# Plain float32 instead of split products for output weights, keys, values and weighted values; the last mixture all split

**Trace summary.** How to read it: one execution, slowest core, us unless ns; L and a number is a source line. 1 busy time by engine, 2 the same in 40 slices (tenths; PEclk the granted TensorE clock), 3 DMA queues, 4 the chain that set the end, 5 groups by cost and what they waited for, 6 DMA issues and landing times.

```text
span 253.9 us, 3791 instructions; the slowest of 8 cores (250.6 to 253.9 us)
## 1 busy us (share of the span) xinstructions
PE 214.3 (84%) x1231; PEld 170.3 (67%) x1231; DVE 172.3 (68%) x393; ACT 148.7 (59%) x366; POOL 108.3 (43%) x91
## 2 busy tenths in 40 slices
PE   1896987899399889985989896799978787999995
PEld 0553766698285677764868675698967655777784
DVE  2733789857638746486779999778893546576562
ACT  2417793346455887824247875568884655666821
POOL 6110042004423877922725995576854300504500
PEclk9999999999859999587999999799997999999999
DMA  3899994203867020001003941335220189940000
GB/s 73 250 230 343 340 331 143 83 0 98 208 192 250 0 85 0 3 0 66 19 0 112 279 171 20 106 124 155 96 96 31 42 271 289 350 166 0 1 3 21
DMA packets 8995, 32.03 MB, mean 126 GB/s; under 512 B 2320, under 2 KB 2832, under 8 KB 8976
## 3 DMA queue, kind: packets, MB, share of 16 engines
q1 hardware_dynamic: 8976, 31.79, 40.1%
HBM read 31.66 MB, written 0.13 MB: 125 GB/s over the span
## 4 chain that ended last, share of the span: by engine, by line
PE 49%; DVE 18%; ACT 9%; issue 8%; POOL 7%; DMA 5%; SPq 2%; ACTq 0%; DVEq 0%
PE banks L637 29%; DMA w_raw<-in_weights 5%; DVE w_raw_r L1026 5%; ACT w_hi L420 4%; PE banks L694 3%; POOL w_raw_r L344 3%; PE banks L916 2%; PE banks L711 2%; PE banks L829 2%; PE banks L719 2%; ACT work_r L409 2%; POOL work L393 2%; POOL work L368 2%; PE banks L645 1%; PE banks L641 1%
## 5 line engine op out<-in xcount | busy, mean ns | idle before, releaser
L344 POOL TENSOR_TENSOR w_raw_r<-w_raw,w_hi 128x512 fp32r<-128x512 f32 (+4 forms) x30 | 46.4, 1547 | 24.1 <-ACT w_hi L420 24.0
L420 ACT ACTIVATE w_hi<-w_raw 128x768 fp32r<-128x768 f32 (+4 forms) x49 | 46.0, 942 | 0.5 <-DMA w_raw<-in_weights 0.5
L409 ACT ACTIVATE work_r<-banks 128x512 fp32r<-128x512 f32 (+1 forms) x53 | 30.6, 587 | 24.0 <-PE banks L916 11.3
L1026 DVE TENSOR_TENSOR w_raw_r<-w_raw,w_hi 128x768 fp32r<-128x768 f32 (+2 forms) x27 | 35.3, 1319 | 2.2 <-ACT w_hi L420 1.9
L637 PE MATMUL banks<-work_r 128*128 128x256 f32 (+1 forms) x144 | 28.9, 338 | 2.9 <-issue 2.0
L474 ACT ACTIVATE silu_out<-banks 128x256 f32<-128x256 f32 (+1 forms) x33 | 12.4, 380 | 29.0 <-PE banks L637 19.7
L337 POOL TENSOR_TENSOR st<-st,neg_half 128x1 f32<-128x1 f32 (+1 forms) x14 | 7.9, 569 | 49.8 <-DVE st L991 49.8
L637 PEld LDWEIGHTS banks<-work_r 128*128 128x128 f32 x144 | 22.8, 193 | 5.5 <-issue 2.4
L1125 DVE SCALAR_TENSOR_TENSOR hidden<-silu_out,wexp,banks 128x128 f32<-128x128 f32 x48 | 14.5, 344 | 15.7 <-ACT silu_out L474 15.4
L393 POOL TENSOR_TENSOR work<-work 128x512 f32<-128x512 f32 x16 | 17.6, 1106 | 10.2 <-DVE work L1338 10.2
L637 PE MATMUL banks<-w_hi,work_r 128*128 128x256 f32 x80 | 17.9, 307 | 4.1 <-DVE work_r L1269 2.4
(11 more groups left out here) (213 smaller groups left out, 583.2 us busy)
## 6 DMA issues: line engine op xcount, KB each, us to landing
w_raw<-in_weights SPq DMA_DIRECT2D x18, 768.0 KB, 8.3
w_raw<-in_weights SPq DMA_DIRECT2D x20, 512.0 KB, 6.2
work<-in_weights SPq DMA_DIRECT2D x6, 768.0 KB, 13.5
w_raw<-in_weights SPq DMA_DIRECT2D x2, 384.0 KB, 15.3
tables<-in_tables SPq DMA_DIRECT2D x1, 576.0 KB, 15.8
on_all<-in_on_all SPq DMA_DIRECT2D x1, 404.0 KB, 11.4
x<-in_x SPq DMA_DIRECT2D x1, 256.0 KB, 4.4
work<-in_ctx SPq DMA_DIRECT2D x1, 128.0 KB, 2.1
```

What stands on the lines that cost most here:

```text
L344: ins = pool.tensor_tensor(part(j, 1)[:, c], raw_chunk(j)[:, c], f32(part(j, 0))[:, c], ALU.subtract)
L409: act.activation(dst, src, ACT.Copy, scale=scale).then_inc(done, 1)
L420: ins = act.activation(part(j, 0)[:, c], raw_chunk(j)[:, c], ACT.Copy)
L1026: ins = dve.tensor_tensor(part(j, 1)[:, c], raw_chunk(j)[:, c], f32(part(j, 0))[:, c], ALU.subtract)
```

**Starting point.**

| | us |
|---|---|
| median of 3 runs | 253.78 (253.14 to 254.24) |
| profiled execution, its own time | 255.71 |
| its span, slowest core (core 4) | 253.9 |
| spans of the other cores | 250.6 to 251.4 |
| PE busy | 214.3 (84%) |
| DVE busy | 172.3 (68%) |
| ACT busy | 148.7 (59%) |
| POOL busy | 108.3 (43%) |

**Reference program.**

```python
x = x + tanh(g_xattn[0]) * L0_xattn(ctx, layernorm(x))           # a gate of sigmoids
x = x + tanh(g_ffn[0]) * L0_ffn(layernorm(x))                    # dense 1024 + 8 experts, top 2
x = x + tanh(g_xattn[1]) * L1_xattn(layernorm(x), ctx)           # causal, 16 heads of 16, then @ Wout.T
x = x + tanh(g_ffn[1]) * L1_ffn(layernorm(x))

def L1_ffn(h0):                                                  # S=256, H=256, 32 heads of 128, 4 key heads
    h = rmsnorm(h0, ln1_w)
    q, k, v = rope(h @ Wq), rope(h @ Wk), h @ Wv
    o = softmax(causal(q @ k.T / sqrt(128))) @ v                 # 32 heads in 8 groups of four ("quads")
    x = h0 + o.reshape(S, 32 * 128) @ Wo
    t = rmsnorm(x, ln2_w)
    s = sigmoid(t @ Wr); w = top8_weights(s + bias)              # 32 experts
    moe = sum_e w[e] * ((silu(t @ Wg[e]) * (t @ Wu[e])) @ Wd[e])
    shared = silu(t @ Wsg) * (t @ Wsu) @ Wsd
    return x + moe + shared
```

**Change tried.**

- `o0` to `o7` (output weights of the self attention), `xo` (of the cross attention), `k`, `v`, `q0` and `q1` are not split any more; their products are plain float32. So are the weighted values of the self attention: its values, probabilities and outputs are kept in one float32 copy each.
- The four `moe1` chunks that were plain (3, 6, 9, 12) are split. In the last mixture a chunk is split four steps and not three ahead of its turn in the list, and two chunks, not one, between the self attention and the mixture.
- The splits of `q2` to `q5` move into the cross attention's slots, and the self attention's slots hold 7 splits and not 18.
- The product with `xo` of the core's own rows moves from a slot of the cross attention to its end, ahead of that of the other rows; keys and values of the self attention wait for their rows in another order.

```diff
-WHOLE = [CHUNK[k] for k in ("dense0", "dense1", "moe1_3", "moe1_6", "moe1_9", "moe1_12")]
+WHOLE = [CHUNK[k] for k in ["dense0", "dense1", "xo", "k", "v", "q0", "q1"] + [f"o{_i}" for _i in range(NQ)]]
...
-LO_POOL = [CHUNK[k] for k in (
-    "xkv", "xq", "xo", "k", "v", "q0", "q1", "q2", "q3", "q4", "o0", "q6", "o2", "o4", "o6", "shared", "moe1_1", "moe1_5",
-    "moe1_10", "moe1_14")]
+LO_POOL = [CHUNK[k] for k in ("xkv", "xq", "q2", "q3", "q4", "q5", "moe1_1", "moe1_3", "moe1_5", "moe1_8", "moe1_11", "moe1_14")]
...
-             13: "xq", 14: "xo"}
-X_SPLITS = {3: "k", 5: "v", 7: "q0", 9: "q1"}
-S_SPLITS = {1: "q4", 2: "q5", 3: "o0", 4: "q6", 5: "o1", 6: "q7", 7: "o2", 8: "o3", 9: "o4", 10: "o5", 11: "o6",
-            12: "o7", 13: "shared", 15: "moe1_0", 17: "moe1_1", 19: "moe1_2"}
-F1_SPLITS = {_i: f"moe1_{_i + 3}" for _i in range(2, E1 // 2 - 3)}
+             13: "xq"}
+X_SPLITS = {3: "q2", 5: "q3", 7: "q4", 9: "q5"}
+S_SPLITS = {1: "q6", 3: "q7", 5: "shared", 7: "moe1_0", 9: "moe1_1", 12: "moe1_2", 14: "moe1_3"}
+GAP_SPLITS = ("moe1_4", "moe1_5")
+F1_SPLITS = {_i: f"moe1_{_i + 4}" for _i in range(2, E1 // 2 - 4)}
...
-        xo_sum = [cf.take(2, P) for _ in range(2)]
+        xo_t = cf.take(MTX, S)
...
-        k_t, v_r = cr.pair(G, S), cr.pair(T, G * HD)
-        q_t, o_t = ([cr.pair(QUAD, P) for _ in range(2)] for _ in range(2))
-        prob_t = [cr.pair(T, QUAD, P) for _ in range(2)]
+        o_t = [cf.take(QUAD, P) for _ in range(2)]
+        prob_t = [cf.take(T, QUAD, P) for _ in range(2)]
+        v_r = cf.take(T, G * HD)
+        k_t = cr.pair(G, S)
+        q_t = [cr.pair(QUAD, P) for _ in range(2)]
...
-                if slot == X_OWN_OUT + 1:
-                    rstd(st[:, 1, own])
-                    rstd(st[:, 0, own])
                 for half in range(2):
                     split_lo(X_SPLITS.get(slot - half), (half,))
+            rstd(st[:, 1, own])
+            rstd(st[:, 0, own])
...
-            split_lo("q2")
             rope_add(ROPE.index("q0"))
-            split_lo("q3")
...
-                for i, t, b, _ in halves_at(slot):
-                    act.wait_ge(s["xosum"], i + 1)
-                    copy(xo_t[0][:, 2 * b:2 * b + 2, tokens(t)], xo_sum[b], s["xohi"])
                 split_hi(X_SPLITS.get(slot))
             def rows_of_self(t):
                 act.wait_ge(s["tr_norm"], 4 if t == OWN else 5)
-                gained_hi(xt_a, bank(SELF_ROWS[t]), GAIN_LN1, tokens(t))
+                gained_whole(bank(SELF_ROWS[t]), GAIN_LN1, tokens(t))
             rows_of_self(OWN)
-            split_hi("q2")
-            split_hi("q3")
+            gained_hi(xt_a, bank(SELF_ROWS[OWN]), GAIN_LN1, tokens(OWN))
...
-                copy(v_r[0][:, IN_ORDER[i], :], bank(2 + IN_ORDER[i]), s["v_hi"])
+                copy(v_r[:, IN_ORDER[i], :], bank(2 + IN_ORDER[i]), s["v_hi"])
...
-                copy(prob_t[p // 2 % 2][0][:, :, 2 * (p % 2):2 * (p % 2) + 2, :],
+                copy(prob_t[p // 2 % 2][:, :, 2 * (p % 2):2 * (p % 2) + 2, :],
...
-                    copy(o_t[q % 2][0], bank(values_bank(q)).rearrange("p (h c) -> p h c", h=QUAD), s["ohi"])
+                    copy(o_t[q % 2], bank(values_bank(q)).rearrange("p (h c) -> p h c", h=QUAD), s["ohi"])
...
-            split_hi("moe1_4")
+            split_hi(GAP_SPLITS[0])
             act.wait_ge(s["logits"], 2)
             act.activation(bank(6, E1, 2 * E1), bank(6, 0, E1), ACT.Sigmoid).then_inc(s["route_a"], 1)
-            act.wait_ge(s["xt_lo"], XT_MOE1)
-            gained_whole(bank(4), GAIN_LN2, P)
+            split_hi(GAP_SPLITS[1])
...
             def heads_out(t):
-                pe.wait_ge(s["xolo"], 2 if t == OWN else 2 * T)
-                wait_split(pe, "xo")
+                j = CHUNK["xo"]
+                wait_loaded(pe, j)
                 for m in range(MTX):
-                    last = product3(bank(X_OUT[t], 0, H), lambda l: xo_t[l][:, m, tokens(t)],
-                                    lambda r: part(CHUNK["xo"], r, m * H, (m + 1) * H), start=m == 0, stop=m == MTX - 1)
+                    if m % 2 == 0:
+                        pe.wait_ge(s["xosum"], m // 2 + (1 if t == OWN else 3))
+                    last = pe.matmul(bank(X_OUT[t], 0, H), xo_t[:, m, tokens(t)], raw_chunk(j)[:, m * H:(m + 1) * H],
+                                     start=m == 0, stop=m == MTX - 1, skip_group_check=True)
                 last.then_inc(s["xout"], 1)
             pe.wait_ge(s["mask_ready"], 1)
             for slot in range(X_SLOTS):
...
-                if slot == X_OWN_OUT:
-                    heads_out(OWN)
...
+            heads_out(OWN)
+            heads_out(1 - OWN)
             keep_busy(BUSY_SELF, 0)
-            heads_out(1 - OWN)
             rows_of_self(OWN)
             def keys(i):
                 j = CHUNK["k"]
-                wait_split(pe, j)
-                pe.wait_ge(s["xt_lo"], XT_SELF)
+                wait_loaded(pe, j)
+                pe.wait_ge(s["xt_whole"], 3 * KT)
                 for g in (2 * i, 2 * i + 1):
                     for k in range(KT):
                         c = (k * G + g) * HD
-                        last = product3(bank(ROPE_BANK[f"k{i}"], g % 2 * S, (g % 2 + 1) * S),
-                                        lambda l: part(j, l, c, c + HD), lambda r: xt_a[r][:, k, :], start=k == 0,
-                                        stop=k == KT - 1)
+                        last = pe.matmul(bank(ROPE_BANK[f"k{i}"], g % 2 * S, (g % 2 + 1) * S), raw_chunk(j)[:, c:c + HD],
+                                         xt_whole[:, k, :], start=k == 0, stop=k == KT - 1, skip_group_check=True)
                 last.then_inc(s["k_mm"], 1)
             def values(t):
                 j = CHUNK["v"]
-                wait_split(pe, j)
+                wait_loaded(pe, j)
+                pe.wait_ge(s["xt_whole"], (2 if t == OWN else 3) * KT)
                 w = G * HD
                 for k in range(KT):
-                    last = product3(bank(2 + t), lambda l: xt_a[l][:, k, t * P:(t + 1) * P],
-                                    lambda r: part(j, r, k * w, (k + 1) * w), start=k == 0, stop=k == KT - 1)
+                    last = pe.matmul(bank(2 + t), xt_whole[:, k, tokens(t)], raw_chunk(j)[:, k * w:(k + 1) * w],
+                                     start=k == 0, stop=k == KT - 1, skip_group_check=True)
                 last.then_inc(s["v_mm"], 1)
             def query_transposes(q):
                 u = ROPE.index(f"q{q}")
...
                 last.then_inc(s["q_tr"], 1)
             def queries(q):
                 j = CHUNK[f"q{q}"]
-                wait_split(pe, j)
+                if j in WHOLE:
+                    wait_loaded(pe, j)
+                    pe.wait_ge(s["xt_whole"], 2 * KT)
+                else:
+                    wait_split(pe, j)
+                    pe.wait_ge(s["xt_lo"], XT_SELF)
                 if q:
                     pe.wait_ge(s["rope_v"], 3 * (ROPE.index(f"q{q - 1}") + 1))
                 w = QUAD * HD
                 for k in range(KT):
+                    if j in WHOLE:
+                        last = pe.matmul(bank(6), xt_whole[:, k, tokens(OWN)], raw_chunk(j)[:, k * w:(k + 1) * w],
+                                         start=k == 0, stop=k == KT - 1, skip_group_check=True)
+                        continue
                     last = product3(bank(6), lambda l: xt_a[l][:, k, OWN * P:(OWN + 1) * P],
                                     lambda r: part(j, r, k * w, (k + 1) * w), start=k == 0, stop=k == KT - 1)
                 last.then_inc(s["q_mm"], 1)
-            keep_busy(BUSY_OTHER, 0)
+            queries(0)
             rows_of_self(1 - OWN)
-            pe.wait_ge(s["xt_lo"], XT_SELF - KT)
-            queries(0)
-            keys(0)
             pe.wait_ge(s["xplo"], len(X_UNITS))
             values(OWN)
+            keys(0)
             query_transposes(0)
             queries(1)
             values(1 - OWN)
             def probabilities_t(p):
                 pe.wait_ge(s["pn"], p + 1)
                 if p >= 2:
-                    pe.wait_ge(s["plo"], p - 1)
+                    pe.wait_ge(s["phi"], p - 1)
                 else:
-                    pe.wait_ge(s["v_lo"], T)
+                    pe.wait_ge(s["v_hi"], T)
                 for t in range(T):
                     for e in range(2):
                         last = pe.transpose(bank(2 + p % 2, (2 * t + e) * P, (2 * t + e + 1) * P),
...
                     last = pe.matmul(o, ident16[:, :], mask16[:, P:XB], start=False, stop=True, skip_group_check=True)
                 last.then_inc(s["sc"], 1)
             def weighted_values(q):
-                pe.wait_ge(s["plo"], 2 * q + 2)
+                pe.wait_ge(s["phi"], 2 * q + 2)
                 if 0 < q < NQ - 1:
-                    pe.wait_ge(s["olo"], q)
+                    pe.wait_ge(s["ohi"], q)
                 g = q * QUAD * G // NH
                 for t in range(T):
```

(73 more changed lines are left out.)

**Effect.** Change in run time: -1.5%.

The changed kernel takes 250.58 us (median), against 253.78 us before; the ratio is 0.9853, with a 95% interval of 0.9814 to 0.9892. It is 3.2 us or 1.5% faster; 6.3 us were forecast.

What follows compares the result with a forecast made beforehand. TensorE was taken to set the pace only in the self attention's middle, with VectorE and GpSimd loaded before it. 3 + 1 us added against 11 gone, rounded down to 6 us faster, gave 247.5 us, between 242.5 and 253.5.

Steps and rivals of the forecast that it cites:

- The mixture: Last mixture: four steps turned to split give back 2.0 us, less VectorE and ScalarE hold-up; counted as 1 us.
- The sign: Self attention, 136 to 159 us: VectorE was read as working 22.4 of 23 us, a load the change would lift.
- The last sum: Whole kernel: 3 + 1 us of added work on the path against 11 us gone, giving 6 us faster.
- rounded down for new waits: Whole kernel: the closing allowance for new waits, with which the sum was given as 6 us faster.
- The prices of a matmul: TensorE: 512-wide part 1.72 us plain against about 1.39 split; 0.33 us per head group for weighted values, 0.33 for output.
- The net 7 us of added work: TensorE: 5.3 us for eight head groups plus 2.6 us for other products, less 1 us from the mixture.
- the added passes would be hidden in part: Attentions: of net 7 us more TensorE work, only some 3 us falls where TensorE is already full.
- The places: Expected back: 5 us at the start of the self attention, 3 in its tail, 3 between the attentions.
- The reason given for the gain between them: Between the attentions: 3 us back because the own rows' output no longer interrupts the sums of the other rows.
- The rival: Self attention: waits come from its chain, not load; 7 us paid, 3 back, 257.5 us. Slower overall had chance 0.13.

**Why the prediction was right in direction and too large.**

**The main cause of the measured outcome: the change took low halves off VectorE, ScalarE and GpSimd in the attentions, which gained 8.0 us although TensorE had more to do, and lost 4.4 us in the last mixture (5.7 on the slowest core), where a GpSimd subtraction now blocks one of VectorE for its whole length.** With GpSimd filling zeros instead of reading and subtracting, the mixture took 44.75 us and not 50.1, and the whole kernel 244.0 us: the blocking costs up to 5.35 us. With GpSimd's instructions only cut into quarters, the same work, the mixture took 46.85 us and the kernel 246.91. With the last mixture put back as it was before and the attentions left as changed, the kernel took 245.24 us.

**The mixture was the step that failed.** The prediction counted 2.0 us of shorter TensorE steps and 1 us that busier VectorE and ScalarE would hold up, so a mixture 1 us shorter; it got 4.4 us longer. The rest of the step is near: without the collision the mixture is 0.95 us shorter than before. Only this difference is measured. By the starts in the trace of before a plain step takes 2.72 us and a split one 2.31, so four steps give an estimated 1.6 us, not 2.0, and the part held up would be some 0.7. What the step left out, a term put at nothing, was that VectorE's low halves of weights read both inputs from SBUF, as do GpSimd's, and that the two do not run side by side. In the last mixture of before each of VectorE's subtractions of 768 columns took 0.95 us, and GpSimd's three of 1536 columns held none of them up; with all chunks split, the fourth subtraction began 0.2 us behind GpSimd's and took 4.08 us instead of 0.95, and a later one 3.92. The expert's hidden rows, next in VectorE's queue, came late, and TensorE waited 4.3 us for them, where it had waited 0.2. On two of the eight cores the granted clock fell after the first of these stalls (to 0.69 on average over the next 5 us, on one of them) and the mixture took 51.4 and 51.6 us; one of the two is the slowest core. With GpSimd filling zeros the clock stayed at 1.00 and the mixture took 44.7 to 44.8 us on every core compared. The Trainium skill, in "SBUF — State Buffer", section "Who interferes with whom", says it so: a VectorE instruction with two SBUF inputs contends with a GpSimd instruction that reads SBUF, not with one that only writes, and the second to issue blocks until the first is done. The traces agree on both halves: 4.08 us under a GpSimd subtraction, which kept its own 3.49 us, and 0.95 us under a GpSimd memset.

**The sign was there before.** The prediction read VectorE's busy time in the self attention, 22.4 of 23 us, as work. In that trace one subtraction of 1024 columns took 4.69 us beside three instructions of GpSimd, where it takes 1.23 alone: 3.5 of the 22.4 us were blocked time, on the core that the page shows. It was the slowest core, and where it lost the time is this stretch: 55.1 us between the scores, 51.8 on the other seven. In the first mixture, which the change leaves as it is, a subtraction of 768 columns took 2.12 us beside one of GpSimd's.

**The last sum does not follow from its terms.** The 1 us of the mixture is a gain where the prediction adds up TensorE's work (5.3 + 2.6 - 1, about 7) and a cost in its last line (3 + 1 against 11). Taken as a gain throughout, the sum is 9 us and not 7; and "rounded down for new waits" took off 1 us that no row gives, so 6, and 6.3 in the figure of 247.5. The two slips brought the forecast nearer to what was measured, which is luck. A gain of 1.5%, less than the 2% from which a kernel counts as faster here, is the case of "same", to which the prediction gave 0.11 against 0.76 for faster.

**The prices of a matmul were right, the total was not seen.** A plain pair of 512-wide products was put at 1.72 us against 1.39 split, 0.33 us more per group of heads for the weighted values and as much for the output. In the changed trace a plain output product takes 1.73 us from start to start, and the records of the plain weighted values are as long as those of the plain 512-wide products before, 592 ns each. The net 7 us of added work do not show in TensorE's busy time, which went from 214.3 to 216.4 us on the pages and from 47.1 to 50.0 us between the scores; where the rest is was not looked for.

**That the added passes would be hidden in part, and more than paid, was right.** The forecast for the attentions was 3 us of added work on the path against 11 us gained, 8 net; they gained 8.0. With the weighted values split again, TensorE had an estimated 2.6 us less to do, and the self attention from its first scores to the last normalisation took 70.4 us instead of 68.3; with the outputs and their weights split again, 68.9. (The kernels took 253.14 and 251.47 us; part of that is the clock in the mixture.) VectorE was busy 45.7 of 51.8 us between the scores before and 32.9 of 51.4 after. Whether its load, its place in the chain or the blocking by GpSimd held TensorE up there was not separated: with the values split again four of its weight subtractions also took 0.7 to 0.8 us longer, beside GpSimd's instructions.

**The places were partly wrong, and that they add up to 8 is in part luck.** 5 us were expected at the start of the self attention, less the 3 us of added passes: 2 net. 0.5 us came between its first and last scores and 1.0 us ahead of them. 3 us were expected in the tail and 3.75 came. 3 us were expected between the attentions and 2.05 came, and 0.7 us came inside the cross attention, where none was expected. The reason given for the gain between them, that the own rows' output no longer interrupts the sums, was not it: with these rows put back where they stood the stretch grew by 0.2 us only. What is left as a candidate are the halves of sums and rows that are no longer made there; that was not tested alone. In all, runs account for 2.1 us (the halves of the weighted values), 0.6 us (those of the outputs) and 1.35 us (one subtraction in the tail) of the 8.0.

**The tail (last scores to last normalisation) is explained in part.** The trace of before has this on core 0: VectorE subtracts 1536 columns (L1026) between the last maximum and the last reciprocals (L1338), GpSimd's scaling waits for those, and TensorE waits 2.35 us for GpSimd.

```profile
184.81 2.31 DVE L1026 TENSOR_TENSOR w_raw_r<-w_raw,w_hi 128x1536 fp32r<-128x1536 f32 x1 [0.21 <-ACT w_hi L420]
187.04 0.21 DVE L1338 RECIPROCAL work<-work 128x2 f32<-128x2 f32 x2
...
187.27 2.04 POOL L393 TENSOR_TENSOR work<-work 128x512 f32<-128x512 f32 x2 [1.77 <-DVE work L1338]
...
188.37 0.65 PE L916 MATMUL banks<-ident,work 128*128 128x128 f32 x4 [2.35 <-POOL work L393]
```

```profile
186.00:189.00 3.00, 0.65 (x5) 0.42 (x4) 2.44 (x5) 0.70 (x2) 1.73 (x2) 1.00 0.79 262
189.00:196.00 7.00, 6.53 (x30) 5.52 (x30) 2.08 (x3) 4.16 (x5) 3.94 (x3) 0.76 0.00 0
```

TensorE was busy 0.65 of 3 us, and in the 7 us after it the granted clock was 0.76 on average: part of them at the lower of its two levels, 1.2 and not 2.4 GHz. In the changed kernel the tail has a clock of 1.00. The subtraction itself began 0.3 us behind one of GpSimd's of 1.02 us and took 2.31 us, where it takes 1.76 with GpSimd out of the way. Putting such a subtraction back in that slot, where it took 1.76 us, made the tail 1.35 us longer, with TensorE waiting 1.5 us and the clock still at 1.00. Moving the weight splits to the last slots but with GpSimd on this one, splitting the values, both together, and splitting the outputs left the tail between 16.3 and 17.0 us. So the slot is one part. The trace of before also has the blocking, the fall of the clock and a wait of 1.4 us for the low half of the last outputs (0.3 us with the outputs split again); that these make up the rest is not shown by a run.

**The rival did not happen.** It said that the waits in the self attention come from its chain of score, maximum, exponential and transpose and not from load, so that all 7 us are paid and only 3 come back, 257.5 us. The attentions gained 8.0 us, and restoring halves made them slower though it shortened the matmuls. A low half that TensorE waits for is a link of that chain as well as load (1.6 us of waits for those of the probabilities, with the values split again), so the runs refute the rival's price and do not separate the two reasons.

**What to carry to other kernels.**

When work moves between engines, look at what will run beside what, and not only at the sum of each: here VectorE's and GpSimd's subtractions, both with two SBUF operands, excluded each other for a whole instruction, and one of 3.5 us on the engine with time to spare stopped the other in the middle of its chain. If both must work, cut the slow one's instructions short (3.25 us back here). Before calling an engine full, compare each of its instructions with the shortest of the same shape: 4.69 us against 1.23 is waiting, though it counts as busy. Giving a nearly full TensorE products that are a quarter longer (1.72 us against 1.39) can still pay, if the splits that it saves hold TensorE up; put one part back to see which.

**What the runs showed of the hardware.**

- GpSimd's subtraction of 1536 columns takes 3.49 us where VectorE's does not hold it up, and 3.9 to 4.25 us where it does.
- Cutting it in four made the four together 4.65 us beside VectorE, and still brought 3.25 us.
- A GpSimd memset of the same 1536 columns takes 1.38 us and does not disturb a VectorE subtraction (0.95 us under it, 0.95 without).
- The blocked time counts in the trace as busy time of the blocked instruction (4.08 us for one of 0.95), and the chain has 2.58 us of it as "issue": neither names the engine that blocks. The two engines' timelines beside each other show it.
- After the same stall, TensorE busy 2.85 of 5 us, the granted clock in the next 5 us was 0.69 on one core and 1.00 on another.
